# Two cross-attention blocks and two FFNs: loads on another queue, finer pieces, and a shorter lag in layer 1

**Trace summary.** How to read it: one execution, slowest core, us unless ns; L and a number is a source line. 1 busy time by engine, 2 the same in 40 slices (tenths; PEclk the granted TensorE clock), 3 DMA queues, 4 the chain that set the end, 5 groups by cost and what they waited for, 6 DMA issues and landing times.

```text
span 194.6 us, 2939 instructions; the slowest of 8 cores (192.0 to 194.6 us)
## 1 busy us (share of the span) xinstructions
PE 140.8 (72%) x1020; PEld 90.3 (46%) x1020; DVE 141.5 (73%) x269; ACT 69.6 (36%) x137; POOL 62.9 (32%) x87
## 2 busy tenths in 40 slices
PE   5791793096897777727996889987978579996412
PEld 5780561052344345515764658676755133342200
DVE  1558579999977148997898949788396995557571
ACT  2042021024798844402322221334111085888200
POOL 8412419999983314993000000100100000004040
PEclk9997599555799999675999999999979755799985
DMA  4948916940000000000000000102301100000003
GB/s 133 243 126 140 222 56 137 226 114 1 1 5 3 3 0 0 0 0 3 0 0 0 0 2 3 54 28 67 94 3 42 42 2 4 1 5 2 2 0 108
DMA packets 13089, 9.11 MB, mean 47 GB/s; under 512 B 2065, under 2 KB 12433, under 8 KB 13074
## 3 DMA queue, kind: packets, MB, share of 16 engines
q1 hardware_dynamic: 11872, 7.87, 16.1%
q10 hardware_dynamic: 1202, 1.05, 2.3%
HBM read 5.18 MB, written 0.52 MB: 29 GB/s over the span
## 4 chain that ended last, share of the span: by engine, by line
DVE 33%; issue 27%; PE 22%; ACT 6%; DMA 6%; POOL 2%; SPq 2%; ACTq 0%; DVEq 0%; POOLq 0%
PE banks L248 9%; DVE negmax L936 6%; DMA w_kv<-in_L_xattn_kv_b 4%; ACT probs L646 3%; PE banks L242 3%; PE banks L223 3%; SPq L531 2%; DVE grid L68 2%; DVE f L67 2%; PE banks L306 2%; DVE f L64 2%; DMA q_stack<-q_parts 2%; DVE small L61 2%; DVE f L66 1%; DVE f L65 1%
## 5 line engine op out<-in xcount | busy, mean ns | idle before, releaser
L936 DVE TENSOR_REDUCE negmax<-banks 128x2 f32<-128x512 f32 x64 | 39.6, 682 | 6.4 <-PE banks L270 6.4
L646 ACT ACTIVATE probs<-banks 128x512 f32<-128x512 f32 x64 | 33.9, 600 | 21.5 <-PE banks L287 21.3
L270 PE MATMUL banks<-k_stack,q_stack 48*128 48x256 f16 x128 | 15.7, 335 | 13.0 <-DMA q_stack<-q_parts 7.1
L248 PE MATMUL banks<-w_gu,f_qT 128*128 128x352 f32 x64 | 21.4, 482 | 0.7 <-ACT f_qT L594 0.7
L306 PE MATMUL banks<-probs,v_aug 128*32 128x256 f32 x256 | 19.7, 431 | 2.9 <-ACT probs L646 1.9
L774 POOL TENSOR_TENSOR rstd_Q<-var_eps_Q,minus_half 128x2 f32<-128x2 f32 x2 | 1.4, 688 | 49.5 <-DVE var_eps_Q L886 49.5
L287 PE MATMUL banks<-q_stack,k_stack 50*128 50x256 f16 x128 | 14.4, 320 | 2.7 <-DVE negmax L936 2.1
L248 PEld LDWEIGHTS banks<-w_gu,f_qT 128*128 128x128 f32 x64 | 12.4, 200 | 6.6 <-ACT f_qT L594 0.9
L270 PEld LDWEIGHTS banks<-k_stack,q_stack 48*128 48x128 f16 x128 | 5.6, 110 | 21.0 <-issue 18.1
L774 POOL TENSOR_TENSOR rstd_L<-var_eps_L,minus_half 128x2 f32<-128x2 f32 x2 | 1.4, 694 | 42.3 <-DVE var_eps_L L886 42.3
L800 POOL TENSOR_TENSOR wf<-wf 128x384 f32<-128x384 f32 x12 | 11.5, 991 | 9.6 <-DVE wf L928 9.6
(11 more groups left out here) (115 smaller groups left out, 242.1 us busy)
## 6 DMA issues: line engine op xcount, KB each, us to landing
k_stack<-k_parts SPq DMA_DIRECT2D x24, 64.0 KB, 2.4
q_stack<-q_parts SPq DMA_DIRECT2D x20, 64.0 KB, 2.4
nat_gate<-in_L_ffn_w_down SPq DMA_DIRECT2D x1, 704.0 KB, 7.9
nat_gate<-in_L_ffn_w_gate SPq DMA_DIRECT2D x1, 640.0 KB, 8.6
nat_up<-in_L_ffn_w_up SPq DMA_DIRECT2D x1, 640.0 KB, 5.7
xr<-in_x SPq DMA_DIRECT2D x2, 256.0 KB, 6.4
out<-y SPq DMA_DIRECT2D x2, 256.0 KB, 2.2
ctxT<-in_ctx ACTq DMA_DIRECT2D x2, 192.0 KB, 6.4
```

Source lines behind the costliest of these rows:

```text
L248: last = nc.tensor.matmul(dst, a(c), b(c), start=(c == chunks[0]), stop=(c == chunks[-1]))
L270: last = nc.tensor.matmul(bank_of(name)[:, t * N:(t + 1) * N], stack["q"][b][rows, p, t * P:(t + 1) * P], stack["k"][b][rows, p, :], start ...
L646: read(nc.scalar.activation(probs[:, h % 8, :], bank_of(name), ACT.Exp, scale=SCALE), name)
L936: read(nc.vector.tensor_reduce(negmax[l][b][:, :, j, p], bank_of(name).rearrange("p (t k) -> p t k", t=T), AX_X, ALU.max, negate=True), name)
```

**Starting point.**

| what | value |
|---|---|
| device time, 3 runs | median 196.71 us (196.25 to 196.81) |
| the profiled execution | 196.45 us, span 194.6 us on its slowest core |
| busy, TensorE (PE) | 140.8 us (72%) |
| busy, DVE | 141.5 us (73%) |
| busy, ACT (ScalarE) | 69.6 us |
| busy, POOL | 62.9 us |
| row maxima on DVE, L936 | 64 of 682 ns |
| chain that ended last | DVE 33%, issue 27%, PE 22%, ACT 6%, DMA 6% |
| first row maximum of layer 1 starts | 141.90 us |
| a group's maxima split on DVE, L948 and L949 | 0.17 and 0.18 us |
| DMA issues of stack parts: landing | 2.4 us (median) |
| last DVE operation (result of sequence 1, L1031) | 191.30 us, 0.75 us long |

**Task.**

```python
x = x + cross_attention(layernorm(x), ctx, q_w, q_b, kv_w, kv_b) @ proj_w + proj_b
# FFN: every operand of the three products is quantized to FP4 in blocks of 16
h = silu(q4(layernorm(x)) @ q4(w_gate).T) * (q4(layernorm(x)) @ q4(w_up).T)   # 704 wide
x = x + q4(h) @ q4(w_down).T
x = x + cross_attention(layernorm(x), ctx, Wq, Wkv)      # rows masked by the pad mask
x_int = clip(round(x / s), -127, 127)
x = x + (x_int * s) @ (ternary_weight - 1) + bias
```

**Patch.**

- The loads of `up`, `down`, layer 1's `kv`, the projection weight and its bias are issued by ACT, in that order in its program, and no longer by SyncE among the stack fills. The projection's bias is one row, and is added in the projection by a matmul with a row of ones. Two memsets move from POOL to DVE.
- POOL quantizes the weights with the next weight's block scaling ahead of the last one's final products. On DVE the scale and step of `down` move from behind layer 0's maxima into their midst. The transposes of `up` go into steps 17 to 20 of layer 0, those of `down` ahead of the first FFN product.
- The FFN's input is quantized, transposed and copied by block t. Sequence 0's two blocks and its first hidden block come before sequence 1's projection on DVE's list.
- The first query product, the query of sequence 1 in layer 1, the last stage (integers, product, result) and the stores go by halves. The adding of the last bias moves from POOL to DVE.
- In layer 1 the maxima go by two pairs (eight groups for four), and T runs 5 steps behind S for 8.
- DVE's `m_f`, `w_t` and `asc` work moves.

```diff
-LAG = 8
+GROUP = (4, 2)
+LAG = (8, 5)
...
-                if n % HALF == 1 and HALF < n <= B * NP + 1:
-                    u = n // HALF - 1
-                    max_t(l, u // 2, u % 2)
-                m = n - LAG
+                if (n - 1) % GROUP[l] == 0 and GROUP[l] < n <= B * NP + 1:
+                    p = n - 1 - GROUP[l]
+                    max_t(l, p // NP, p % NP // GROUP[l])
+                m = n - LAG[l]
...
-            weight(1)
             o_rows(0, 1)
+            weight(2)
+            input_t(0, 0)
+            gates_ups(0, 0)
+            project_t(1)
+            input_t(1, 0)
             project(1)
-            gate_up(0)
...
-            keep_busy(24)
+            keep_busy(8)
+            late_query_features(0)
             attend(1, 0)
...
+            whole = I // P * P
+            load("up", nat["up"][:, 0:IC - 1, :], w_up[0:whole, :].rearrange("(c p) n -> p c n", p=P))
+            load("up", nat["up"][0:I - whole, IC - 1, :], w_up[whole:I, :])
             values_in(0, 0)
+            act.wait_ge(sem("down_padded"), 1)
+            load("down", nat["down"][:, :, 0:I], w_down.rearrange("(c p) n -> p c n", p=P))
+            load("kv1", w_kv1[0:CK, :, :], wkv1_t.rearrange("(c p) n -> p c n", p=CK))
             values_in(0, 1)
+            load("pj", w_pj[:, :, :], proj_w.rearrange("(c p) n -> p c n", p=P))
+            load("pb", pb[:, :], proj_b.unsqueeze(0))
...
-            weight(0, "gate")
+            weight_blocks(0, "gate")
+            weight_grid(0)
+            weight_blocks(1, "up")
             weight_products(0)
-            weight(1, "up", lambda: [biased(b) for b in batches])
+            weight_grid(1)
+            weight_blocks(2, "down")
             weight_products(1)
-            weight(2, "down", lambda: inverse_deviation("F", 0))
+            weight_grid(2)
+            inverse_deviation("F", 0)
             weight_products(2)
...
-            for n in range(5, 8):
+            for n in range(4, 7):
                 maxima(0, n)
             weight_step(1)
-            for n in range(8, 16):
+            for n in range(7, 10):
                 maxima(0, n)
             weight_scale(2, "down")
+            for n in range(10, 14):
+                maxima(0, n)
+            weight_step(2)
+            maxima(0, 14)
+            maxima(0, 15)
...
             outputs(0, 0)
             add_projection(0)
-            weight_step(2)
+            quantize_input(0, 0)
             outputs(0, 1)
-            quantize_input(0)
...
-            add_projection(1)
-            quantize_input(1)
+            quantize_input(1, 0)
             for c in range(2):
                 hidden(0, c, 0)
             quantize_hidden(0, 0)
+            add_projection(1)
+            quantize_input(0, 1)
+            quantize_input(1, 1)
```

More of the change, by code:

```diff
@@ L39 @@
 NP = H // 2
-HALF = NP // 2
 HROW = P // 2
@@ L226, in features, with first_query, tokens @@
                 filled(last, name)
-            def tokens(name, xT, w, rows, col):
+            def first_query():
+                for m in range(2):
+                    take_bank(pe, f"q00{m}")
+                    for c in range(2):
+                        last = nc.tensor.matmul(bank_of(f"q00{m}")[:, 0:N], w_q0[:, c, m * P:(m + 1) * P],
+                                                yT[0][:, c, :], start=(c == 0), stop=(c == 1))
+                    filled(last, f"q00{m}")
+            def tokens(name, xT, w, rows, col, bias=None):
                 take_bank(pe, name)
                 for t in range(T):
+                    if bias is not None:
+                        nc.tensor.matmul(bank_of(name)[:, t * C:(t + 1) * C], one_row[:, :], bias[:, :],
+                                         start=True, stop=False)
                     for c in range(2):
@@ L340, in o_rows, with project_t, rows_t, input_t @@
                     filled(last, name)
+            def project_t(b):
+                pe.wait_ge(sem(f"o_n_ready0{b}"), T)
+                transpose32(f"OX{b}", o_n[b])
             def project(b):
                 pe.wait_ge(sem("loaded_pj"), 16)
-                pe.wait_ge(sem(f"o_n_ready0{b}"), T)
-                transpose32(f"OX{b}", o_n[b])
+                pe.wait_ge(sem("loaded_pb"), 16)
+                pe.wait_ge(sem("one_row_set"), 1)
                 wait_read(pe, f"OX{b}")
[L348 to L353, removed]
+                tokens(f"PJ{b}", yT[b], w_pj, (P, P), 0, pb)
+            def rows_t(name, src, t):
+                take_bank(pe, name)
+                for c in range(KC):
+                    last = nc.tensor.transpose(bank_of(name)[:, c * P:(c + 1) * P], src[:, t, c * P:(c + 1) * P],
+                                               ident[:, :])
+                filled(last, name)
+            def input_t(t, b):
+                pe.wait_ge(sem(f"f_q_ready{b}"), t + 1)
+                rows_t(f"FT{t}{b}", f_q[b], t)
             def gate_or_up(kind, t, c, b):
@@ L389, in query1_features, with late_query, late_query_features, integers_t @@
                 features(f"q1{b}", w_q1, yT[b], (P, P))
[L391 to L395, removed]
+            def late_query(t):
+                pe.wait_ge(sem("Q_y1"), t + 1)
+                rows_t(f"QX1{t}", y[1], t)
+            def late_query_features(t):
+                pe.wait_ge(sem("loaded_q1"), 16)
+                name = f"q11{t}"
+                wait_read(pe, f"QX1{t}")
+                take_bank(pe, name)
+                for m in range(2):
+                    for c in range(KC):
+                        last = nc.tensor.matmul(bank_of(name)[:, m * P:(m + 1) * P], w_q1[:, c, m * P:(m + 1) * P],
+                                                yT[1][:, c, t * P:(t + 1) * P], start=(c == 0), stop=(c == KC - 1))
+                filled(last, name)
+            def integers_t(t, b):
+                pe.wait_ge(sem(f"l_x_ready{b}"), t + 1)
+                transpose16(f"XI{t}{b}", [l_x[b][:, t, c * P:(c + 1) * P] for c in range(KC)])
+            def linear(t, b):
                 pe.wait_ge(sem("w_t_ready"), 1)
-                wait_read(pe, f"XI{b}")
-                name = f"LF{b}"
+                wait_read(pe, f"XI{t}{b}")
+                name = f"LF{t}{b}"
                 take_bank(pe, name)
[L400 to L404, removed]
+                for c in range(KC):
+                    last = nc.tensor.matmul(bank_of(name)[:, 0:C], l_xT[b][:, c, t * P:(t + 1) * P], w_t[:, c, :],
+                                            start=(c == 0), stop=(c == KC - 1))
                 filled(last, name)
@@ L447, in _ @@
                 attend(0, n)
+            weight_t(1, 0, 0)
             attend(0, 17)
+            weight_t(1, 0, 1)
             attend(0, 18)
             o_rows(0, 0)
-            for n in range(19, 22):
-                attend(0, n)
+            weight_t(1, 1, 0)
+            attend(0, 19)
+            weight_t(1, 1, 1)
+            attend(0, 20)
+            project_t(0)
+            attend(0, 21)
             project(0)
@@ L521, in fill_stack @@
                 for part in range(2):
-                    if part == 0 and (w, l, b) != ("q", 0, 0):
+                    if (w, l, b, part) == ("q", 0, 0, 0):
+                        continue
+                    if (w, l, b, part) == ("q", 0, 0, 1):
+                        wait_read(sp, "q001")
+                    elif part == 0:
                         sp.wait_ge(sem(f"{w}{l}_hi{b}"), 2 if (w, l) == ("q", 0) else 1)
@@ L578, in _ @@
                 fill_stack(w, 1, b)
-            fill_stack("q", 1, 1)
+            for j in range(2):
+                wait_read(sp, f"T01{H - 2 + j}")
+            sp.wait_ge(sem("q1_hi1"), 1)
+            fill_late(0, (0, 2), 0)
+            wait_read(sp, "q110")
+            fill_late(0, (1,), 1)
+            wait_read(sp, "q111")
+            fill_late(1, (1,), 1)
             for b in batches:
-                for f in range(2):
+                for f in range(NP // GROUP[1]):
                     load_max(1, b, f)
             for b in batches:
-                store(b)
-            sp.wait_ge(sem("out_stored"), 16 * B)
+                for t in range(T):
+                    store(t, b)
+            sp.wait_ge(sem("out_stored"), 16 * B * T)
         @block.scalar
@@ L609, in parts_hi, with first_query, late_query, late_query_hi @@
                 else:
+                    wait_filled(act, name)
                     nc.scalar.activation(hi, halves_of(name), ACT.Copy).then_inc(sem(f"{w}{l}_hi{b}"), 1)
+            def first_query():
+                hi = parts["q"][0][:, 0, :, :]
+                act.wait_ge(sem("loaded_qb"), 16)
+                for m in range(2):
+                    wait_filled(act, f"q00{m}")
+                    nc.scalar.activation(hi[:, m, :], bank_of(f"q00{m}")[:, 0:N], ACT.Identity,
+                                         bias=qb[:, m:m + 1]).then_inc(sem("q0_hi0"), 1)
+                    act.wait_ge(sem("q0_hi0"), m + 1)
```

(103 more changed lines are left out.)

296 lines of the change are left out of this document (147 added, 149 removed).

**After the run.** The edit cost 3.9% of the run time.

| | kernel before | changed kernel | ratio |
|---|---|---|---|
| first measurement | 196.48 us (195.98 to 196.81) | 205.33 us (203.75 to 206.88) | 1.039 (1.030 to 1.048) |
| the same two kernels beside the experiments | 196.37 us (195.69 to 196.69) | 199.67 us (198.93 to 199.93) | 1.017 (1.013 to 1.020) |

The change makes the kernel slower; 188.7 us with a range of 184 to 194 had been forecast. In the first measurement pairs of cores had mean granted clocks of 0.75 to 0.78 (shares of full speed), in the traced execution by long stretches at 0.81, and as the same kernel took 199.67 us without them, about 5.7 us of the 205.33 are not explained by its order of work.

The account below looks back on a forecast made before the run. DVE was taken to set the pace through layer 0's maxima, share the FFN with PE and lead layer 1; 196.7 - 5.5 (FFN) + 1 (layer 0) - 2.5 (layer 1) - 1 (last stage) = 188.7 us, 8 in 10 between 184 and 194.

Parts of the forecast that it names:

- I take 5.5 us off at the FFN's end: FFN: earlier PE entry, less contention and a step moved ahead, less smaller operations, end the FFN 5.5 us sooner.
- The entry to the FFN: FFN start: input quantized in halves, first block 3 to 4 us, so PE begins the FFN some 8 us earlier.
- 4 us of contention: FFN input's quantization on DVE: having most of POOL's work done first saves about 4 us.
- a step of 2.9 us: FFN: a step moved ahead, counted as a saving of 2.9 us.
- 2 us for smaller operations: FFN: the smaller operations cost about 2 us, set against the savings.
- most of the early start is given back: FFN: not all of PE's 8 us stays, since DVE has nearly as much to do until the FFN's end.
- Layer 0's end: Layer 0's maxima: down's scale and step on full DVE cost 2 us, less 1 for the earlier first query.
- Layer 1's lag: Layer 1: three fewer steps of 1.5 us would give 4.6 us; 2.5 kept, as PE's work stays.
- The fear that each of eight groups would wait for its DMA: Layer 1, strongest opposing case: each group waits some 1.9 us beyond two steps of maxima, 15 us in all.
- Its 200 us: Whole kernel: end time if layer 1's eight groups wait 15 us, with the FFN's gain; slower by over 0.3%: 0.07.
- The last stage in halves: End of the kernel: doing the last stage in halves gives 1 us.

**Why the prediction was wrong.**

The forecast was 188.7 us, faster by 8 us; measured were 205.33 us, and 199.67 in a second measurement, for 196.4.

- **Main cause: one order in the FFN that the sum never looked at.** The change moves the gate and up products of sequence 1's block 1 on TensorE ahead of the transposes and the down product of sequence 0's block 1. TensorE's list is in order, and VectorE's too: VectorE wants the down product before it takes the hidden products that free the banks. So VectorE waits 3.60 us for the down product, TensorE 2.98 us for banks, and then runs at a clock of 0.5, at which the query product takes 3.75 us for 1.97. With this order alone put back, the kernel took 193.28 us for 199.67; with this order alone put into the kernel before, that took 202.64 us for 196.37. It is worth 6.4 and 6.3 us, more than the whole slowdown of 3.3 us. The step of the prediction that failed is "I take 5.5 us off at the FFN's end": it came from the earlier entry and the total of VectorE's work, and took for granted that no engine would wait anew between entry and end. What was missing was to lay TensorE's new list beside VectorE's for each bank.
- **The clock is part of that cost.** From the waits alone I had expected 3 us from the order; with it put back the first maximum of layer 1 came 6.8 us earlier. Some 4.0 us of that are TensorE's later restart behind the pause, and 2.8 us the low clock after it: the work from there to the last transposes of the FFN took 11.07 us for 8.28. The granted clock was 0.66 from 130 to 140 us, right behind the pause, for 1.00 there with the order put back (on core 3 it was still 1.00 in the pause, from 128 to 130 us, and 0.50 from 132 to 138 us). That the low clock belongs to the pause is read from the two kernels with this order, where waits of 2.98 and 3.01 us were each followed by a clock of 0.50; what sets the clock was not shown.
- **The entry to the FFN: right mechanism, and a size that came near partly by luck.** Halving the quantization of the FFN's input, with GpSimd mostly done, was put at 3 to 4 us for the first block, and TensorE's start at 8 us earlier. The first block took 3.7 us, and TensorE's first FFN transposes follow the adding of sequence 0's projection by 8.3 us for 16.2 (core 3), so 7.9 us sooner. As the projection itself came later, the first hidden product was computed at 86.5 us for 96.0 (medians of the cores). With the order put back, from that adding to layer 1's first maximum it took 67.5 us for 72.0, so 4.5 us for the 5.5 forecast. The parts that the prediction named, 4 us of contention and a step of 2.9 us less 2 us for smaller operations, add to 4.9 and not to 5.5; the contention was worth 3.8 us (in the kernel before one input took 8.8 us beside GpSimd and 5.0 us with GpSimd idle), the step took 2.0 us where it stood, and the smaller operations cost 3.6 us over the four blocks (all on core 3), together 2.2 us. The rest of the 4.5 us stood in no term: the work on the last product's weight and scale (1.4 us) left this stretch, and VectorE waited less in it. With TensorE made to wait for both blocks again the kernel took 207.22 us for 199.67. That most of the early start is given back was foreseen: at the second pair of hidden products VectorE stands at 104.8 us for 104.1, since sequence 1's projection and quantization now come in between.
- **Layer 0's end: a term too small.** I charged 1 us net, for the scale and step of the `down` weights on a full VectorE (2 us, less 1 for the earlier first query). The projection of sequence 0 was added 3.2 us late (73.3 us for 70.1). The last maxima of layer 0 ended only 1.0 us late (59.2 for 58.2), so most of the delay comes behind them, on TensorE: with 12 more transposes of `up` (some 2 us) and two bias products (0.67 and 0.69 us) ahead of the projection it is busy 9.96 us of 10 between 60 and 70 us, for 7.69. Some of it goes with TensorE's clock. On five of eight cores of the changed kernel it was below full between 60 and 65 us (0.50 to 0.80), and on none before; the projection came 2.6 us late on core 0, which had full clock there, and 4.7 us late on core 3, which had 0.50. The one run that moved VectorE's scale and step back, 216.56 us, cannot tell whose load this is: it made TensorE wait 9 us for the weights of `up`, which GpSimd had in its list behind those of `down`. So this part is read from the trace only.
- **Layer 1's lag: a term that the slowest core did not get.** I kept 2.5 us for three steps fewer. The stretch from the first maximum to the last output's product did shrink by 2.5 us (37.5 for 40.0, medians), but with the old groups and lag it is 38.8, and the time is the same: 193.35 us for 193.28. As the traces read, three steps fewer saved 3.0 us behind the last maximum, and twice as many groups cost 1.7 us ahead of it; that leaves 1.3 us on the median core and nothing measurable in the device time. The other 1.2 us came without the lag. The fear that each of eight groups would wait for its DMA was unfounded in size: on core 3 VectorE waits once 1.48 us and near the end 0.19 us at a time. (Its 200 us was also added wrongly: 196.7 - 5.5 + 1 + 15 - 1 is 206.)
- **The last stage in halves** gave 1.2 us (from the last output's product to the end 10.2 us for 11.4), for 1 forecast.
- **What stays open: 5.7 us of the first measurement.** There pairs of cores were granted 0.81 (in the traced execution from 88 us on, on cores 0 and 1), and every one of its six executions had pairs of cores at mean clocks of 0.75 to 0.78, as these two had (0.77 and 0.78). The same program ran at 199.67 us with no such stretch in another session, so its order of work doesn't bring it on by itself. Nor is the new order needed for it, if such a mean clock stands for the stretch in an execution without a trace too: of four executions with the order, groups and lag put back, one had two pairs of cores at 0.77 to 0.78 and took 197.17 us, for 192.74 to 193.63 in the others. Whether the rest of the change makes the chip more prone to it, or the chip and the session decide, isn't known; the kernel before took 195.98 to 196.81 us beside the first measurement, and beside the experiments no core of it had a mean clock under 0.83. In the traced execution cores 0 and 1 had the stretch, while cores 2 and 3 of the same die reached 1.00 (from 112 to 120 us, for 0.81 on cores 0 and 1). What sets it off was not shown.

The sum as measured, with the order put back, is a gain of 3.3 us (196.56 to 193.28), not 8; the order then takes 6.4 us. On the median core the parts add to more, -3.2 + 4.5 + 2.5 + 1.2 = 5.0 us.

**What to carry to other kernels.**

When engines with fixed lists share a ring of banks, moving a group of products ahead of another is not free even if the mover has time: write down which engine frees each bank, and what that engine waits for first. Such a wait is paid once as time, and again where TensorE is granted a lower clock behind the pause (here 4.0 and 2.8 us, with 0.50 for 1.00). A large change should be measured in parts: here its other parts together gave 3.3 us, and a single order hid them behind a loss twice as large. And an experiment that moves one engine's work back has to be checked for what now waits on it: with the scale of one weight put back on VectorE alone, another weight came 7.6 us later from GpSimd, TensorE stood still for 9 us, and the run said nothing of the load that it was made to test.

**What the runs showed of the hardware.**

- Adding a bias of 256 values by a matmul with one row of ones took 0.67 to 0.69 us for each block of 128 tokens at full clock (the changed kernel, core 0, 68.83 and 70.50 us), while the two products of 128 rows beside it took 1.13 us together: here a contraction over a single row cost no less than one over 128.
- A third granted clock, 0.81, beside 1.00 and 0.50, held from 88 us to the end of the program, apart from drops to 0.5 (from 132 to 136 us, for one), on cores 0 and 1 and not on cores 2 and 3 of the same die (the changed kernel, first measurement). Eight gate and up products took 5.95 us at it (core 1, 93.03 us) and 4.90 us at 1.00 (core 3, 93.86 us).
- The same VectorE operation on float32 in SBUF took 0.96 us with GpSimd busy and 0.29 us with GpSimd idle on 256 columns (the kernel with the weights of `down` put back, core 3), and 1.10 and 0.43 us on 512 columns (the kernel before, core 3): 3.3 and 2.6 times as long.
